# Single rows of a graph kernel addressed by byte offset, and a column gathered row by row every fifth group

### What is the reference?

```python
edge_input = concat([x[src], x[dst]], axis=-1)            # 25000 x 256
h = relu(edge_input @ msg_w1 + msg_b1)
message = h @ msg_w2 + msg_b2
messages = segment_sum(message, dst, num_segments=100000)
u = relu(concat([x, messages], axis=-1) @ upd_w1 + upd_b1)
y = x + u @ upd_w2 + upd_b2
out = (y - mean(y)) / sqrt(var(y) + 1e-5)                 # over the 128 features
```

### What does the change do?

A second table, `list_at`, holds the row numbers multiplied by the 512 bytes of a row, as VectorE writes them in two operations before the first step; the table for the last rows of the output gets the same factor in one more operation. The single-row DMAs then take their address from a flat byte view of `x` and `out`, with the register's value as offset. The sync engine gathers the fourth source column of every fifth group from 5 to 45, nine columns in place of seven, in steps of 26, 26, 26, 25 and 25 rows in place of 24, 20, 24, 20, 20 and 20. GpSimd leaves those columns out, so it issues two indirect DMAs less.

```diff
@@ -10,6 +10,7 @@
 F32R = mybir.dt.float32r
 BF16 = mybir.dt.bfloat16
 I32 = mybir.dt.int32
+U8 = mybir.dt.uint8
 
 P = 128
 QUAD = 4
@@ -28,8 +29,8 @@
 FIRST = 2
 
 
-BY_ROW_STEPS = (24, 20, 24, 20, 20, 20)
-BY_ROW_LAST = 42
+BY_ROW_STEPS = (26, 26, 26, 25, 25)
+BY_ROW_FIRST, BY_ROW_LAST = 5, 45
 
 
 
@@ -57,9 +58,12 @@
     SPLIT = 10
     REST_ROWS = E - P * (COLS - 1)
     assert 0 < REST_ROWS <= 2 * BY_ROW_STEPS[1] and sum(BY_ROW_STEPS) == P
-    BY_ROW = [g for g in range(len(BY_ROW_STEPS), BY_ROW_LAST + 1, len(BY_ROW_STEPS))]
-    assert BY_ROW[-1] <= BY_ROW_LAST and BY_ROW_LAST + 4 < GROUPS - 1
+    BY_ROW = [g for g in range(BY_ROW_FIRST, BY_ROW_LAST + 1, len(BY_ROW_STEPS))]
+    assert BY_ROW_FIRST >= len(BY_ROW_STEPS) and BY_ROW_LAST + 4 <= GROUPS
     assert E % SPLIT == 0 and N < FAR
+    ROW = 4 * D
+
+    x_bytes, out_bytes = (rows.rearrange("n f -> (n f)").bitcast(U8) for rows in (x, out))
 
     src_pad = nc.dram_tensor("src_pad", [E_PAD], I32).ap()
 
@@ -142,8 +146,10 @@
         list_rows = sb("list_rows", [P, 2, 3, P], I32)
         list_rows_f = sb("list_rows_f", [P, 2, 3, P])
 
+        list_at = sb("list_at", [P, 2, 2, P], I32)
+
         out_rows = sb("out_rows", [REST, P], I32)
-        same_rows_f = sb("same_rows_f", [REST, P])
+        same_rows_f, out_rows_f = sb("same_rows_f", [REST, P]), sb("out_rows_f", [REST, P])
 
         node_xT = sb("node_xT", [P, 2, 2, W], F32R)
         node_u = sb("node_u", [P, 2, W])
@@ -207,8 +213,9 @@
         src_gathered, dst_gathered = (sems(n, AHEAD) for n in ("src_gathered", "dst_gathered"))
         scattered = sems("scattered", EDGE_RING)
         src_by_row, rest_by_row = sems("src_by_row", 2), sem("rest_by_row")
-        same_rows_made, out_rows_made, sp_scattered, act_scattered = (
-            sem(n) for n in ("same_rows_made", "out_rows_made", "sp_scattered", "act_scattered"))
+        list_at_made, same_rows_made, out_rows_f_made, out_rows_made, sp_scattered, act_scattered = (
+            sem(n) for n in ("list_at_made", "same_rows_made", "out_rows_f_made", "out_rows_made", "sp_scattered",
+                             "act_scattered"))
         turned, turn_copied = sem("turned"), sem("turn_copied")
         low_made, weights_high, weights_low = sem("low_made"), sem("weights_high"), sem("weights_low")
         pre_done, u_done = sem("pre_done"), sem("u_done")
@@ -260,11 +267,12 @@
             c, g = COLS - 1, GROUPS - 1
             _, index = nc.values_load_multi_w_load_instructions(
                 out_rows[c % P:c % P + 1, first:first + n], engines=[kind],
-                min_val=0, max_val=N - 1, skip_runtime_bounds_check_because="what lies outside of the output is skipped")
+                min_val=0, max_val=ROW * (N - 1), skip_runtime_bounds_check_because="what lies outside of the output is skipped")
             eng.wait_ge(dve_normed, g + 2)
             eng.wait_ge(z_stored[g % RING], stored(g))
             for p, i in enumerate(index):
-                eng.dma_start(out[bass.ds(i, 1), :], edge_z[first + p:first + p + 1, g % EDGE_RING, QUAD - 1, :],
+                eng.dma_start(out_bytes[bass.ds(i, ROW)].rearrange("(a f) -> a f", a=1),
+                              edge_z[first + p:first + p + 1, g % EDGE_RING, QUAD - 1, :].bitcast(U8),
                               bounds_check="skip_entire_dma").then_inc(done, 16)
 
         def src_gathered_to(g):
@@ -309,13 +317,14 @@
 
             def load_numbers(c, what, first, n):
                 _, index = nc.values_load_multi_w_load_instructions(
-                    list_rows[c % P:c % P + 1, c // P, what, first:first + n], engines=[mybir.EngineType.SP],
-                    min_val=0, max_val=N - 1, skip_runtime_bounds_check_because="it is the number of a row of x")
+                    list_at[c % P:c % P + 1, c // P, what, first:first + n], engines=[mybir.EngineType.SP],
+                    min_val=0, max_val=ROW * (N - 1), skip_runtime_bounds_check_because="a row of x begins there")
                 return index
 
             def rows_by_row(to, index, first, done):
                 for p, i in enumerate(index):
-                    sp.dma_start(to[first + p:first + p + 1, :], x[bass.ds(i, 1), :]).then_inc(done, 16)
+                    sp.dma_start(to[first + p:first + p + 1, :].bitcast(U8),
+                                 x_bytes[bass.ds(i, ROW)].rearrange("(a f) -> a f", a=1)).then_inc(done, 16)
 
             def numbers_of(t):
 
@@ -390,7 +399,7 @@
             sp.wait_ge(goes_on_out, 16)
             load_same(0)
             load_x(2)
-            sp.wait_ge(lists_in, 16 * 6)
+            sp.wait_ge(list_at_made, 2)
             rows = numbers_of(0)
             for t in range(STEPS + 2):
                 if has_nodes(t + 3):
@@ -842,7 +851,14 @@
                 last = list_rows_f[0:REST, 1, :, :]
                 dve.tensor_tensor(same_rows_f[:, :], last[:, NEXT, :], last[:, DST, :], ALU.is_equal).then_inc(same_rows_made, 1)
                 dve.wait_ge(same_rows_made, 1)
-                dve.scalar_tensor_tensor(out_rows[:, :], same_rows_f[:, :], float(FAR), last[:, DST, :], ALU.mult, ALU.add).then_inc(out_rows_made, 1)
+                dve.scalar_tensor_tensor(out_rows_f[:, :], same_rows_f[:, :], float(FAR), last[:, DST, :], ALU.mult, ALU.add).then_inc(out_rows_f_made, 1)
+                dve.wait_ge(out_rows_f_made, 1)
+                dve.tensor_scalar(out_rows[:, :], out_rows_f[:, :], float(ROW), None, ALU.mult).then_inc(out_rows_made, 1)
+
+            def make_list_at():
+                dve.wait_ge(lists_f, 2)
+                for k, n in ((0, P), (1, REST)):
+                    dve.tensor_scalar(list_at[0:n, k, :, :], list_rows_f[0:n, k, SRC:DST + 1, :], float(ROW), None, ALU.mult).then_inc(list_at_made, 1)
 
             def mark_sums():
                 dve.wait_ge(in_order, 1)
@@ -906,6 +922,7 @@
                     dve.tensor_tensor(b_row[:, k + 1:k + 2, :], part, b_split[:, k, 0:1, :], ALU.subtract).then_inc(rest_made, 1)
             weights_low_part(0, upd1_parts, w_upd1, upd1_in, 16)
             make_tables()
+            make_list_at()
             for t in range(STEPS):
                 step(t)
                 if t == 1:
```

### Where does the old version spend its time?

How to read it: one execution, slowest core, us unless ns; L and a number is a source line. 1 busy time by engine, 2 the same in 40 slices (tenths; PEclk the granted TensorE clock), 3 DMA queues, 4 the chain that set the end, 5 groups by cost and what they waited for, 6 DMA issues and landing times. The chain is left out here.

```text
span 738.6 us, 17776 instructions
## 1 busy us (share of the span) xinstructions
PE 697.9 (94%) x4521; PEld 581.6 (79%) x4521; DVE 686.0 (93%) x1507; ACT 652.9 (88%) x1429; POOL 557.0 (75%) x589
## 2 busy tenths in 40 slices
PE   1999999999999999999999999999999999999960
PEld 1788888888888888888888888888888888888840
DVE  4799999999999999999999999999999999999961
ACT  1699999999999999999999999999999999999971
POOL 6777777777777777777777777777777777777776
PEclk9999999999999999999999999999999999999995
DMA  5755675665665665675575666576476566563332
GB/s 157 250 171 178 203 260 183 226 231 192 219 230 185 229 225 179 215 244 180 195 251 194 206 228 205 167 253 222 165 241 221 177 233 234 169 239 115 130 137 99
DMA packets 43069, 148.44 MB, mean 201 GB/s; under 512 B 15275, under 2 KB 18030, under 8 KB 30425
## 3 DMA queue, kind: packets, MB, share of 16 engines
q1 hardware_dynamic: 22323, 110.88, 41.2%
q0 software_dynamic: 18496, 36.40, 18.1%
q10 hardware_dynamic: 2148, 0.02, 0.2%
HBM read 84.71 MB, written 64.25 MB: 202 GB/s over the span
## 5 line engine op out<-in xcount | busy, mean ns | idle before, releaser
L611 ACT ACTIVATE node_z<-node_z,shift,scale 128x128 f32<-128x128 f32 x735 | 303.3, 489 | 0.0
L949 POOL DMA_INDIRECT out<-edge_z,out_t x195 | 190.7, 978 | 60.0 <-issue 58.6
L923 POOL DMA_INDIRECT dst_x<-in_x,dst_t x187 | 177.3, 948 | 57.1 <-issue 54.6
L923 POOL DMA_INDIRECT src_x<-in_x,src_t x180 | 171.7, 954 | 54.9 <-issue 51.9
L480 PEld LDWEIGHTS out_ps<-w_out,node_u 128*128 128x128 f32 x1568 | 206.7, 192 | 6.8 <-ACT node_u L593 0.7
L480 PE MATMUL out_ps<-w_out,node_u 128*128 128x128 f32 x1568 | 206.8, 275 | 0.1
L718 DVE BATCH_NORM_STATS2 stats<-node_z 128x6 f32<-128x256 f32 x392 | 149.8, 424 | 1.8
L697 DVE TENSOR_TENSOR node_xT<-turned_ps,node_xT 128x512 fp32r<-128x512 f32 x196 | 134.5, 686 | 9.1 <-ACT node_xT L585 2.6
L593 ACT ACTIVATE node_u<-pre_ps,b_u 128x512 f32<-128x512 f32 x196 | 133.9, 683 | 4.2 <-PE pre_ps L448 4.0
L713 DVE TENSOR_TENSOR node_z<-out_ps,node_x 128x512 f32<-128x512 f32 x196 | 133.2, 680 | 2.3 <-PE out_ps L480 2.2
L585 ACT ACTIVATE node_xT<-turned_ps 128x512 fp32r<-128x512 f32 x196 | 115.1, 587 | 7.3 <-PE turned_ps L440 7.3
(11 more groups left out here) (97 smaller groups left out, 968.6 us busy)
## 6 DMA issues: line engine op xcount, KB each, us to landing
node_x<-in_x SPq DMA_DIRECT2D x49, 1024.0 KB
out<-node_z SPq DMA_DIRECT2D x48, 1024.0 KB
src_x<-in_x SPq DMA_DIRECT2D x936, 0.5 KB
same<-goes_on SPq DMA_DIRECT2D x24, 256.0 KB
out<-edge_z,out_t POOLq DMA_INDIRECT x195
dst_x<-in_x,dst_t POOLq DMA_INDIRECT x187
src_x<-in_x,src_t POOLq DMA_INDIRECT x180
out<-node_z SPq DMA_DIRECT2D x1, 832.0 KB
```

Source lines behind the costliest of these rows:

```text
L611: scaled = act.activation(z, z, ACT.Identity, bias=shift[:, t % 2, b:b + 1], scale=scale[:, t % 2, b:b + 1])
L923: pool.indirect_dma_start(to[:, j, :], None, x[:, :], bass.IndirectOffsetOnAxis(ap=index[:, c + j:c + j + 1], axis=0)).then_inc(done, 16)
L949: pool.indirect_dma_start(out[:, :], bass.IndirectOffsetOnAxis(ap=index[:, j:j + 1], axis=0), rows[:, j, :], None, bounds_check=N - 1, oob ...
```

### How long did it take before?

| | before |
|---|---|
| time, median of 3 runs | 738.66 us (738.62 to 738.9) |
| the profiled execution: its time, its span | 740.22 us, 738.6 us |
| TensorE matmuls (PE) | 697.9 us busy, 94% |
| VectorE (DVE) | 686.0 us busy, 93% |
| ScalarE (ACT) | 652.9 us busy, 88% |
| GpSimd (POOL) | 557.0 us busy, 75% |
| indirect DMAs of GpSimd | 195 to `out`, 187 for `dst_x`, 180 for `src_x` |
| single-row loads of `src_x` by the sync engine (SP) | 936, 0.5 KB each |
| GpSimd idle before indirect DMAs, put down to "issue" | 58.6 + 57.1 + 53.7 us |

### Did it help?

Change in run time: +8.4%.

The changed kernel takes 801.04 us (798.27 to 803.62) where the kernel before takes 738.75 us (medians of five runs each): 1.084 times as long, with a 95% interval of 1.083 to 1.086, or 62.3 us more. The predicted range ended at 740.7 us.

The account below looks back on a forecast made before the run. The prediction took TensorE, busy for all 100 of 100 us in the steady stretch, to bound the kernel. GpSimd 0, VectorE +0.5 and sync engine 0 gave 738.66 - 0 + 0.5 + 0 = 739.2 us, range 738.0 to 740.7.

Parts of the forecast that it names:

- that the sync engine keeps up, at a cost of 0: Sync engine's queue: 1.76 us idle after a step of 24 rows, two more rows cost 0.8 us; cost 0.
- The rival that was named: First steps: sync engine behind, delivers loads or stores late, TensorE stands; about 742 us; slower by over 0.2% given 0.22.
- GpSimd's two indirect DMAs, gain 0: Tail, GpSimd's last writes: 2.5 us saved become a longer wait for the last node store; gain 0.
- VectorE's added operations, +0.5 us: Two operations before VectorE's first step, one after its second, 1.05 us in all; half reaches TensorE, +0.5 us.
- Cheaper addressing only adds spare time: Sync engine's single rows: it keeps up even if none gets cheaper, so cheaper addressing only adds spare time; cost 0.

### Why was the prediction wrong?

**The main cause.** The steps of 26, 26, 26, 25 and 25 rows make three of five loads of row numbers begin at entries 26, 78 and 103 of a row of 4-byte numbers, off a 16-byte boundary. Such a load leaves a gap of 5.4 to 6.0 us between the last single row and the next store, against 2.2 to 2.6 us for the two that begin at entries 0 and 52 and 1.5 to 2.0 us in the kernel before, whose loads all begin at a multiple of four entries. The sync engine falls behind, stores the node rows late, and VectorE, then TensorE, waits for the buffer. With the loads alone moved to multiples of four entries, everything else of the change kept, the kernel takes 738.69 us, not 801.04; with the table of the kernel before moved by four bytes, so that all its loads begin off a boundary, it takes 828.48 us, not 738.75.

**The step that failed: that the sync engine keeps up, at a cost of 0.** The prediction set two more rows in a step of 24, 0.8 us, against the 1.76 us of idle time seen in one step, and had no term for the loads of row numbers. They stand in the gap between the last row and the store, and the new step sizes took three of five of them from under 2 us to over 5. The rows were not what failed. A step got 4.3 more on average (128 / 5 against 128 / 6), not two, but they are also cheaper, so that all rows of a step take no longer: 25.6 x 0.334 = 8.6 us with the aligned loads against 21.3 x 0.413 = 8.8 us before. With steps of 28, 24, 28, 24 and 24 rows, nine columns take 738.29 us, in a single run.

**How 62 us come together.** With all loads on the boundary a step of the sync engine has about 2.1 us of idle time in TensorE's 14.09 us. Against that kernel the changed one pays, a step:
- register loads: (3 x 5.65 + 2 x 2.3) / 5 = 4.3 in place of 2.2 us, +2.1;
- single rows: 0.375 in place of 0.334 us, 25.6 of them, +1.05;
- the large DMAs: node load 0.56 in place of 0.36 us, flag load 0.96 in place of 0.50 in every second step, +0.4.

This is 3.55 us, less 2.1 of idle time 1.45 us; measured are 15.57 us a step (28 steps from 116.45 to 552.29 us), 1.48 more than 14.09. Over some 42 steps that makes 62 us. The first term by itself is as large as the idle time. The other two go with having no idle time: with one of the three slow loads moved to the boundary and two left, a delay of 1.4 us a step on average, the kernel takes 767.5 us, with single rows at 0.378 us and no idle time.

**Why 2.1 us of idle time did not take up 1.4.** The sync engine has no idle time at the start, in the kernel before as well (its queue, as start, duration, instruction):

```profile
116.55 0.38 SPq L308 DMA_DIRECT2D out<-node_z  x1
116.99 0.42 SPq L285 DMA_DIRECT2D node_x<-in_x  x1
117.45 0.92 SPq L292 DMA_DIRECT2D same<-goes_on  x1
118.56 8.80 SPq L318 DMA_DIRECT2D src_x<-in_x  x20
```

Here the node load follows the store after 0.06 us, the flag load takes 0.92 us and a row 0.44 us, the longer times again, and this is so in all six steps from 63 to 129 us. The step of 226 us, from which the prediction read its idle time, comes after the engine has caught up. It can catch up only if its step at these longer times is shorter than TensorE's 14.09 us. It lasts 13.2 us in the kernel before (five steps from 63.42 us) and 13.7 us with all loads on the boundary (seven from 61.49 us), and they have idle time from 143 and from 171 us on. It lasts 14.8 us with one of the three slow loads mended and two left, 15.6 us with all three, and neither catches up while rows are fetched. Whether two slow loads would fit for an engine that starts with idle time, no run shows.

**The rival that was named.** The prediction gave about 742 us for a sync engine that is late in the first steps. That stores would be late was right, but it was taken for an affair of the start, brought on by more rows: late at the start the sync engine is in the kernel before too, where TensorE is busy all the same for 90 of the 90 us from 70 to 160 us. What the change does, by its slow loads, is to keep it late through all the steps that fetch rows, and the time named was short by 59 us.

**GpSimd's two indirect DMAs, gain 0: right.** With the loads mended, the first write after the last node store begins after a gap of 2.16 us:

```profile
722.86 0.99 POOL L966 DMA_INDIRECT out<-edge_z,out_t  x1 [0.30 <-issue]
726.01 0.97 POOL L966 DMA_INDIRECT out<-edge_z,out_t  x1 [2.16 <-DMA out<-node_z]
```

Before, that gap was 0.83 us. GpSimd's spare time went into waiting for the store, behind which its seven last writes must stand. The wait grew by 1.33 us, not by the 2.5 us that the two DMAs cost; the last store itself came somewhat earlier in this trace, whose span is 1.5 us shorter than that of the trace before.

**VectorE's added operations, +0.5 us: not seen.** The two before the first step take 0.61 us together. Half of 1.05 us would be a ratio of 1.0007. The byte addresses alone, with the old columns and steps, give 1.0003 (0.9993 to 1.0014), and the whole change with its loads mended 0.9996 (0.9986 to 1.0006). So the 0.5 us are neither shown nor clearly ruled out.

**Cheaper addressing only adds spare time: right, as long as the loads are fast.** With the byte addresses alone the kernel takes 738.89 us, and 24 rows 8.23 us where they took 9.86. TensorE bounds the kernel, so none of it shows.

### What carries over to other kernels?

When an engine that only issues DMAs is nearly full, list all that it does in a step, register loads included, which leave no row of their own in the trace: a gap is work until it is shown to be idle. When a list is cut into parts for such loads, cut it at multiples of four 4-byte entries, or load from the multiple below and drop the surplus. And read the idle time of such an engine at the start too. Here it began behind and had to catch up at the longer times that its DMAs take when it has no idle time: it is this step, 13.7 us with all loads on the boundary and 14.8 with two slow ones, that has to be shorter than the 14.09 us of TensorE.

### What did the runs show of the hardware?

- Register loads from SBUF by the sync engine depend on where they begin. From a 16-byte boundary the gap is 1.6 us for 20 values, 1.8 us for 24 and 2.1 us for 28, 0.06 us more a value; starts at 8 or 12 bytes past one, and at 4 with the moved table, are all slow. Off the boundary it is about 4.6 us for 20 values and 5.4 us for 24, 0.2 us more a value, and 5.4 to 6.0 for 25 and 26. The page "Runtime: NRT & Kernel Launch" of the Trainium skill, section "Instruction fetch mechanics", puts a register load, which is one from HBM there, at about 200 ns a register even in bulk. The loads from SBUF that begin off the boundary come to the same 0.2 us a value, those on it to 0.06 us.
- The number of values counts as well. From a boundary, 26 values take 2.3 us and 27 take 2.5 us, both longer than 28 with 2.1 us: beyond the last whole four, a value costs about 0.2 us here too. These are means over the steps of a kernel that fetch rows.
- A single-row DMA whose offset comes ready in bytes took 0.329 us to issue where one by row number took 0.413 us; the program of the latter has one more instruction for each row.
- Once the sync engine had no idle time, its DMAs took longer: single rows 0.375 to 0.381 us against 0.334, the flag load 0.96 us against 0.50. With the rows put ahead of the large loads the flag load took 0.43 us and the rows still 0.381. The cause of the longer rows was not found.
